# Graph network on one core: where two biases are added in the first map and in the map of the edges' features

**Trace summary.** The page is one execution under the profiler, slowest core; times in us unless marked ns, Lnnn a source line. Parts: engine busy times, 40 slices in busy tenths (PEclk is TensorE's granted clock), DMA queues, the critical chain, the costliest instruction groups (busy, mean ns, idle before and its releaser), DMA issues.

```text
span 2251.2 us, 20350 instructions
## 1 busy us (share of the span) xinstructions
PE 2078.1 (92%) x7057; PEld 1189.2 (53%) x7057; DVE 802.9 (36%) x1525; ACT 580.4 (26%) x1078; POOL 815.2 (36%) x845
## 2 busy tenths in 40 slices
PE   6688888889999999999999999979998899999995
PEld 2355555554454444445544455537893345546674
DVE  8616666669101121000031000046502414535554
ACT  0154444442000032000051000163103433534442
POOL 0373777777756777777773000000000000000000
PEclk8889999999999999999999999989999999999997
DMA  8015556776554422454514444227950000000000
GB/s 256 10 40 199 193 182 237 268 277 240 158 148 154 144 70 85 140 156 147 158 29 113 153 145 159 73 73 244 326 189 0 1 0 5 5 10 8 7 10 16
DMA packets 108585, 271.78 MB, mean 121 GB/s; under 512 B 45759, under 2 KB 72847, under 8 KB 103108
## 3 DMA queue, kind: packets, MB, share of 16 engines
q1 hardware_dynamic: 67636, 189.66, 26.9%
q10 hardware_dynamic: 14224, 80.33, 9.3%
q0 software_dynamic: 26624, 0.48, 0.9%
HBM read 186.68 MB, written 83.70 MB: 120 GB/s over the span
## 4 chain that ended last, share of the span: by engine, by line
PE 86%; DVE 7%; issue 3%; ACT 2%; DVEq 1%; DMA 0%; SPq 0%; ACTq 0%
PE bank L1461 35%; PE bank L1543 15%; PE bank L1496 6%; PE bank L1429 6%; PE bank L1355 5%; PE bank L1531 4%; PE bank L1564 3%; PE bank L1341 3%; DVE emb L641 2%; PE bank L1263 2%; PE bank L1337 1%; PE bank L1304 1%; PE bank L1395 1%; PE bank L1411 1%; PE bank L1305 1%
## 5 line engine op out<-in xcount | busy, mean ns | idle before, releaser
L1461 PE MATMUL bank<-ring,h_nm 128*128 128x512 f32 (+2 forms) x2100 | 800.0, 539 | 4.1 <-PE bank L1461 1.5
L1461 PEld LDWEIGHTS bank<-ring,h_nm 128*128 128x128 f32 x2100 | 394.8, 190 | 374.9 <-issue 200.6
L462 POOL DMA_INDIRECT A_d<-wS,idxA x416 | 414.3, 996 | 240.7 <-issue 125.0
L462 POOL DMA_INDIRECT C_d<-cnt,idxC x416 | 398.3, 957 | 150.3 <-issue 126.6
L1543 PE MATMUL bank<-za,w 128*128 128x512 f32 (+2 forms) x896 | 341.2, 543 | 12.2 <-ACT za L1209 12.2
L1543 PEld LDWEIGHTS bank<-za,w 128*128 128x128 f32 x896 | 171.2, 192 | 181.0 <-issue 133.9
L1355 PE MATMUL bank<-emb,hot 128*128 128x512 f32 x416 | 121.9, 415 | 41.2 <-issue 31.0
L1064 ACT ACTIVATE emb<-bank 128x512 fp32r<-128x512 f32 x208 | 113.0, 595 | 133.5 <-PE bank L1341 133.5
L1147 ACT COPY PT<-bank 128x512 f32<-128x512 f32 (+2 forms) x28 | 14.9, 531 | 512.3 <-PE bank L1461 512.3
L773 DVE BATCH_NORM_STATS2 bst<-HT 128x6 f32<-128x512 f32 (+2 forms) x42 | 26.3, 626 | 329.0 <-ACT HT L1110 329.0
L1496 PE MATMUL bank<-ring,h1hi 128*128 128x398 f32 (+1 forms) x350 | 132.7, 379 | 2.8 <-DVE S_T L901 2.3
(11 more groups left out here) (193 smaller groups left out, 1919.2 us busy)
## 6 DMA issues: line engine op xcount, KB each, us to landing
ring<-A_d SPq DMA_DIRECT2D x75, 795.0 KB, 4.4
ring<-A_d SPq DMA_DIRECT2D x75, 768.0 KB, 4.4
C_d<-zt ACTq DMA_DIRECT2D x25, 1564.0 KB, 5.5
ring<-C_d SPq DMA_DIRECT2D x25, 795.0 KB, 4.4
ring<-C_d SPq DMA_DIRECT2D x25, 768.0 KB, 4.3
chunk<-in_edge_attr SPq DMA_DIRECT2D x103, 128.0 KB
A_d<-wS,idxA POOLq DMA_INDIRECT x416
C_d<-cnt,idxC POOLq DMA_INDIRECT x416, 2.7
```

The costliest lines, as they stand in the source:

```text
L462: pool.indirect_dma_start(dram[:, :], bass.IndirectOffsetOnAxis(ap=idx[:, j:j + 1], axis=0), values[:, j:j + 1], None).then_inc(S[f"{name} ...
L1461: ins = pe.matmul(bank[q][:, 0:w], h_nm[:, k, m * P:m * P + P], ring[:, n_ % NSLOT, at:at + w], start=opens, stop=closes)
```

**Starting point.**

| what | before |
|---|---|
| median of 3 runs | 2254.66 us (2253.91 to 2292.14) |
| profiled execution: its own time, its span | 2253.0 us, 2251.2 us |
| mean granted TensorE clock | 0.969 of full |
| busy, share of span | PE 92%, PEld 53%, DVE 36%, ACT 26%, POOL 36% |
| first map | about 99 to 147 us |
| edges' features | about 156 to 518 us |
| first table's products | from 541 us |

**Computes.**

```python
h = relu(layernorm(x))                                # 3125 nodes x 256
# first network
h = h @ W_in + b_in                                   # the first map
for l in range(3):
    pooled = segment_sum(edge_weight * h[src], dst) + h
    h = relu(bn(relu(bn(pooled @ W1[l] + b1[l])) @ W2[l] + b2[l]))
x = x + h
# second network, 53125 edges with 64 features each
e = relu(edge_attr @ ee_w1 + ee_b1) @ ee_w2 + ee_b2   # the map of the edges' features
agg = segment_sum(relu(layernorm(x))[src] + e, dst)
...                                                   # three maps, with norms
```

**Modification.** The first map's bias product goes; b_in is spread over 128 partitions, and DVE adds it as it takes the result out of PSUM, where ScalarE copied. In the map of the edges' features the bias rows (a high and a low part, partitions 0 and 32) get a second copy at partitions 64 and 96. The first bank's bias product uses rows 0 to 63 alone, the second's rows 64 to 127.

```diff
-        b_in = own("b_in", [1, D])
-        one_row = own("one_row", [1, P])
+        b_in = own("b_in", [P, D])
...
-            sp.dma_start(b_in[:, :], t["L0_gnn_b_in"].rearrange("(a n) -> a n", a=1)).then_inc(S["win_in"], 16)
+            sp.dma_start(b_in[:, :], t["L0_gnn_b_in"].partition_broadcast(P)).then_inc(S["win_in"], 16)
...
-            c(pool.memset(one_row[:, :], 1.0))
...
-            c(dve.memset(two_rows[0:1, :].bitcast(F32), 1.0))
-            c(dve.memset(two_rows[32:33, :].bitcast(F32), 1.0))
+            for r in range(4):
+                c(dve.memset(two_rows[32 * r:32 * r + 1, :].bitcast(F32), 1.0))
...
-                c(dve.tensor_copy(ee1b[0:1, 0:D], b1_row[:, :]))
-                c(dve.tensor_copy(ee1b[0:1, D:2 * D], b1_row[:, :]))
-                for h in range(2):
-                    c(dve.tensor_tensor(ee1b[32:33, h * D:h * D + D], b1_row[:, :], ee1b[0:1, h * D:h * D + D].bitcast(F32),
-                                        ALU.subtract))
+                for r in (0, 64):
+                    for h in range(2):
+                        c(dve.tensor_copy(ee1b[r:r + 1, h * D:h * D + D], b1_row[:, :]))
+                for r in (0, 64):
+                    for h in range(2):
+                        c(dve.tensor_tensor(ee1b[32 + r:33 + r, h * D:h * D + D], b1_row[:, :],
+                                            ee1b[0:1, 0:D].bitcast(F32), ALU.subtract))
...
+            dve.wait_ge(S["win_in"], 32)
+            for b in range(NB):
+                dve.wait_ge(S["w_mm"], b + 1)
+                dve.tensor_tensor(h_nm[:, b, :], bank[2 + b % 2][:, 0:D], b_in[:, :], ALU.add).then_inc(S["win_done"], 1)
...
-                if b:
-                    act.wait_ge(S["w_mm"], b)
-                    act.copy(h_nm[:, b - 1, :], bank[2 + (b - 1) % 2][:, 0:D]).then_inc(S["win_done"], 1)
...
-                    pe.matmul(bank[2 + b % 2][:, 0:D], hT[:, b % 3, kk, :], W_in[:, kk, :], start=kk == 0, stop=False)
-                pe.matmul(bank[2 + b % 2][:, 0:D], one_row[:, :], b_in[:, :], start=False, stop=True
-                          ).then_inc(S["w_mm"], 1)
+                    ins = pe.matmul(bank[2 + b % 2][:, 0:D], hT[:, b % 3, kk, :], W_in[:, kk, :], start=kk == 0,
+                                    stop=kk == DH - 1)
+                ins.then_inc(S["w_mm"], 1)
...
-                    for bk in pair:
-                        pe.matmul(bk[:, :], two_rows[:, :], ee1b[:, :], start=True, stop=False)
+                    for h in range(2):
+                        pe.matmul(pair[h][:, :], two_rows[h * EA:h * EA + EA, :], ee1b[h * EA:h * EA + EA, :],
+                                  start=True, stop=False)
```

More of the change, by code:

```diff
@@ L516, in _ @@
             c(dve.memset(two_rows[:, :].bitcast(F32), 0.0))
-            c(dve.memset(two_rows[0:1, :].bitcast(F32), 1.0))
-            c(dve.memset(two_rows[32:33, :].bitcast(F32), 1.0))
-            dve.wait_ge(S["consts"], 9)
+            for r in range(4):
+                c(dve.memset(two_rows[32 * r:32 * r + 1, :].bitcast(F32), 1.0))
+            dve.wait_ge(S["consts"], 8)
             c(dve.tensor_copy(identR[:, :], ident[0:NR, 0:NR]))
@@ L999, in _ @@
             load_edges(act, t["src"], sH)
-            act.wait_ge(S["consts"], 9)
+            act.wait_ge(S["consts"], 8)
             def clear_rows(b):
@@ L1032, in _ @@
             first_norm(1)
-            for b in range(NB + 1):
+            for b in range(NB):
                 if b + 2 < NB:
                     first_norm(b + 2)
[L1036 to L1040, removed]
-                if b:
-                    act.wait_ge(S["w_mm"], b)
-                    act.copy(h_nm[:, b - 1, :], bank[2 + (b - 1) % 2][:, 0:D]).then_inc(S["win_done"], 1)
+                act.wait_ge(S["w_mm"], max(b - 2, 0))
+                act.wait_ge(S["tr_mm"], b + 1)
+                act.copy(hT[:, b % 3, :, :], bank[b % 2][:, 0:D].rearrange("p (m n) -> p m n", m=DH)
+                         ).then_inc(S["h0T"], 1)
             def own_edges():
@@ L1252, in _ @@
             pe.sem_inc(S["ring_free"], NSLOT)
-            pe.wait_ge(S["consts"], 9)
+            pe.wait_ge(S["consts"], 8)
             def add_equal(i0, i1):
```

**After the run.** The kernel now needs 0.77% less time.

| | before | changed |
|---|---|---|
| median | 2254.28 us (4 runs, 2252.99 to 2292.14) | 2235.97 us (4 runs, 2234.49 to 2239.31) |
| ratio of the runs compared | | 0.9923, 95% interval 0.9903 to 0.9942 |
| profiled execution: time, span | 2253.0 us, 2251.2 us | 2234.49 us, 2232.7 us |
| mean granted clock | 0.969 | 0.970 |
| start of the input's statistics (DVE) | 86.29 us | 87.72 us |

The kernel is 18.3 us faster by these medians, 0.8%, and 17.9 us by the medians of the runs compared. Some executions of the kernel before take 2292 us with a mean granted clock of 0.95; the comparison leaves them out, and experiment 5 has a trace with that mean clock (0.949).

What follows compares the result with a forecast made beforehand. The prediction took TensorE to bound the first map and DVE's loop the edges' stage. Its terms summed as 2254.7 - 15.5 - 1.5 - 2 + 1.5 = 2237 us, range 2228 to 2249 us.

Steps and rivals of the forecast that it cites:

- TensorE sets the first map, and the bias product comes off its length: First map: TensorE stays the limit without the bias products, 25 x 0.62 = 15.5 us saved.
- DVE's addition costs nothing, ScalarE ends sooner: First map: DVE's sum, about 0.41 us a block, fits idle time; ScalarE starts the edges' set-up about 1.5 us sooner.
- The constants delay the tables by 1.5 us: Ahead of the tables, where DVE bounds: four more small steps and two more fills lose 1.5 us.
- The edges' stage keeps its pace: Edges' stage: bias products lie beside DVE's loop, so 104 groups keep 3.3 us each, save the few at the lower clock.
- The groups at the lower clock give 2 us back: Edges' stage: in the few groups at the lower clock TensorE is the longer side; 2 us saved in all.
- The way to the other side, a lower clock in the edges' stage: Idler TensorE gets the lower clock in a third of groups, each about 2 us longer: some 2305 us; slower by over 2%: 0.03.

Runs made afterwards that it cites:

- experiment 5: Kernel before with only the edges' half of the change (side-by-side bias products, extra constant steps), first map as before; 2297.39 us, ratio to before 1.0195.

**Why the prediction came out as it did.**

The forecast was 2237 us, the measured time 2235.97 us. The main cause of the outcome is the first map: it went from 52.4 to 31.8 us, from the end of the norm's statistics (97.30 us before, 98.73 us after) to ScalarE's first step for the edges (149.75 and 130.57 us). That is 20.6 us, more than the whole gain. With the first map's half of the change alone the kernel took 2233.6 us; with the edges' bias products put back to full height the changed kernel took 2236.5 us, as if nothing had been undone. The total fits within 1 us, but by luck in good part: the first map gave 20.6 us where 17 us had been forecast, the edges' stage took 1.3 us more where 2 us less had been forecast, and the two misses, 3.6 and 3.3 us, nearly cancel.

- **TensorE sets the first map, and the bias product comes off its length.** Right in kind, too small in size: the prediction took off the 0.62 us that the chain showed for the product, 15.5 us for 25 blocks. A block lost 0.78 us at the full clock, from 1.86 to 1.08 us, and from the first block's map products to the last's it is 18.2 us (45.4 to 27.2 us). The row's 0.62 us was not all of its cost. The product streams for 0.43 us; it was one row high between products of 128 rows, and with the bias product made 128 rows high, nothing else changed, a block took 1.52 us and the kernel 2245.1 us. So 0.34 us a block were the two changes of height, and 0.15 us of them stood behind the bias product's row, ahead of the next map product, and not in the 0.62 us.
- **DVE's addition costs nothing, ScalarE ends sooner.** Right. DVE adds beside TensorE, 0.42 us a block. What is left of the 20.6 us, 2.4 us, lies behind the start of the last block's products: about 0.8 us is that block's own bias product, and 1.6 us is ScalarE's earlier end, forecast at 1.5 us.
- **The constants delay the tables by 1.5 us.** Right in kind: DVE began the input's statistics 1.43 us later (87.72 against 86.29 us). The term is known only roughly: in the five profiles with the longer constants they began at 87.72 to 89.14 us, in the three with the old ones at 85.90 to 86.88 us. With the first map's half alone, which has the old constants, the kernel was 2.4 us faster than with both halves, where the four runs with both lie 4.8 us apart.
- **The edges' stage keeps its pace, since DVE's one-hots and low parts lie on the chain and the bias products beside it.** Right, and shown three ways: the groups stay 3.12 and 3.52 us apart, TensorE's wait ahead of the sums grew from 0.38 to 0.62 us, and when DVE's step was made 0.4 us shorter beside the side-by-side products, the groups came 0.4 us closer.
- **The groups at the lower clock give 2 us back.** This step failed. The first two distances between groups did shrink by 1.56 us, but with the first map's half of the change alone, and so with full-height products, they shrank by 1.03 us: the side-by-side products gave 0.53 us there. The stage as a whole went from 362.6 to 363.9 us (156.33 to 518.88, 137.16 to 501.04 us), 1.3 us longer. It grew where DVE's loop, of eight groups each, turns over, twelve times in all. Five of the turns went from 4.35 to 4.38 us between groups to 4.47 to 4.49 us, three more from 4.36 to 4.38 us to 4.78, 5.04 and 5.63 us. At the turn of 5.63 us the granted clock fell to 1.2 GHz; that happened at two of the twelve turns, and at one in the kernel before. With nothing changed but the height of the first map's bias product these eight turns kept 4.35 to 4.38 us, and with the first map's half alone they had 4.46 to 4.60 us, while the stage, first to last bias product, took 355.1 us there as before. So a longer DVE program goes with longer turns, and the side-by-side products are not needed for it; what in the program does it was not tried, and 1.3 us between single profiles is little beside the 4.8 us between runs of the changed kernel.
- **The way to the other side, a lower clock in the edges' stage.** It hardly came in the changed kernel: its granted clock from 160 to 420 us was 0.99, as before. It did come when DVE's step was made 0.4 us shorter beside the side-by-side products: the clock fell at six of the twelve turns and the granted clock was 0.96. But the clock was the largest risk at another place. With the edges' half alone, so with the one-row products still in the first map, TensorE in the profiled run stayed at 1.2 GHz for all of that map, 3.47 us a block, and the kernel took 2292 to 2298 us in its four runs; the kernel before took 2292 to 2295 us in 11 of its 20 runs.

In sums from the spans: -20.6 (first map) + 1.4 (constants) + 1.3 (edges) - 0.6 (later stages) = -18.5 us, 2251.2 to 2232.7 us.

**What to carry to other kernels.**

A very small product amid full ones costs more than the row that bears its name: look at the next row too, and compare a whole period of the loop with the sum of what streams in it. Before an engine is relieved, see whether the loop that sets the pace goes through the relieved step; here what TensorE saved became 0.24 us of waiting a group, while 0.4 us off DVE's step came through nearly in full between the turns of its loop (30.4 of about 32 us) and in part over the whole stage (26 of about 41 us). And keep one-row products out of long stretches, or make them full height: the time they cost may not be the worst of them.

**What the runs showed of the hardware that was not expected.**

- **A busy TensorE at the lower clock.** In the first map with one-row bias products TensorE's records cover the time without a gap in both profiles at hand, yet the granted clock was 1.00 in the profiled run of before and 0.50, for 86 us, in the kernel with the edges' half alone; ahead of it TensorE had nearly been idle from 85 to 99 us and stood at 0.50 in both. Of 24 runs with one-row products 15 took 2291 us or more. With the bias product gone, or 128 rows high, 26 runs of six kernels all lay within 5 us of their kernel's median; 6 of these were of the kernel before with nothing changed but that height, and none of them was at the lower clock, while 6 of 10 runs of the kernel before beside them took 2291 us or more. With the edges' half alone the clock rose only in the edges' stage, 5.5 us after that stage's first bias products (198.56 us). So the long stretch at the lower clock came only with one-row products. How they do it is not shown, nor what decides between two runs of one kernel. The Trainium skill, TensorE: Matmul & The Clock Gate, What's actually happening, states that the clock follows how busy TensorE has been; by its records TensorE was as busy here as there, so in this case the busy share alone does not tell the clock.
- **Two products of 64 rows run side by side when they lie on different halves.** Together the pair takes 0.49 us at 512 columns each, against 0.71 us for two of full height, and the map's products start 0.33 us after the pair's first, against 0.65 us. What that was worth to TensorE is 0.24 us a group, as the change of height came to lie ahead of the pair. The Trainium skill, TensorE: Matmul & The Clock Gate, Part 3: Packing small matmuls, states that products on different row groups run concurrently, and the trace agrees.
